# Gated delta attention with a feed-forward layer: where a head's strengths are applied, how often its keys are stored, and the order of the projections' work

**Profile.** One profiled execution on the slowest core, in us unless ns is written; L12 is line 12 of the kernel. 1 busy time (PEld: TensorE's weight loads), 2 busy tenths in 40 slices (PEclk: granted clock), 3 DMA queues, 4 the chain that ended last, 5 costly groups with the idle time before them and its releaser, 6 DMA issues.

```text
span 745.4 us, 16363 instructions; the slowest of 8 cores (722.9 to 745.4 us)
## 1 busy us (share of the span) xinstructions
PE 632.5 (85%) x6062; PEld 456.0 (61%) x6062; DVE 509.4 (68%) x1299; ACT 318.7 (43%) x983; POOL 417.8 (56%) x490
## 2 busy tenths in 40 slices
PE   3967787737889999999999999999998979799963
PEld 1433343325667777778778677776676656568653
DVE  3487868574447767757757768767777768756394
ACT  1566666542536554454444445444344433221100
POOL 7175848484267467667677677676384836441000
PEclk8999799976899999999999999999999999999996
DMA  8267999989552363263353242242121210070000
GB/s 251 65 171 221 218 224 207 198 207 339 202 179 92 109 200 114 72 199 123 106 197 111 91 157 86 72 157 80 65 87 58 87 57 2 2 310 3 0 1 7
DMA packets 57315, 95.50 MB, mean 128 GB/s; under 512 B 3570, under 2 KB 38259, under 8 KB 54804
## 3 DMA queue, kind: packets, MB, share of 16 engines
q1 hardware_dynamic: 55220, 90.78, 38.1%
q10 hardware_dynamic: 2016, 3.67, 4.1%
HBM read 65.83 MB, written 27.82 MB: 126 GB/s over the span
## 4 chain that ended last, share of the span: by engine, by line
PE 53%; DVE 10%; issue 4%; ACT 3%; POOL 2%; DVEq 0%; POOLq 0%
PE ps L695 18%; PE ps L690 5%; PE ps L680 4%; PE ps L737 4%; PE ps L701 3%; PE ps L758 2%; PE ps L706 2%; PE ps L719 2%; PE ps L743 2%; DVE p_top L1567 2%; DVE p_zw L1573 2%; DVE p_gp L1027 2%; PE ps L884 1%; ACT p_cols L920 1%; PE ps L1417 1%
## 5 line engine op out<-in xcount | busy, mean ns | idle before, releaser
L1190 POOL TENSOR_TENSOR p_wd<-p_wd,p_rows 128x128 f32<-128x128 f32 (+2 forms) x95 | 107.7, 1133 | 69.1 <-DVE p_wd L1027 69.1
L695 PE MATMUL ps<-p_wd,p_gp 128*128 128x128 f32 x672 | 112.3, 288 | 3.4 <-POOL p_wd L1190 3.4
L920 ACT ACTIVATE p_rows<-ps 128x256 f32<-128x256 f32 x128 | 51.5, 403 | 148.5 <-PE ps L680 148.5
L194 PE MATMUL ps<-p_xT,p_w 128*128 128x512 f32 (+1 forms) x256 | 104.7, 566 | 11.1 <-DVE p_y L271 6.2
L1027 DVE TENSOR_TENSOR p_gp<-ps,keep_mn 128x256 f32<-128x256 f32 x224 | 102.0, 491 | 6.8 <-PE ps L690 6.8
L271 DVE SCALAR_TENSOR_TENSOR p_y<-ps,p_cw,p_y 128x511 f32<-128x511 f32 (+2 forms) x144 | 79.1, 605 | 33.8 <-ACT p_y L218 33.5
L695 PEld LDWEIGHTS ps<-p_wd,p_gp 128*128 128x128 f32 x672 | 89.5, 192 | 17.9 <-issue 9.9
L194 PEld LDWEIGHTS ps<-p_xT,p_w 128*128 128x128 f32 x256 | 49.9, 208 | 68.2 <-issue 51.6
L1190 POOL TENSOR_TENSOR p_state<-p_state,p_decay 128x512 f32<-128x512 f32 x60 | 77.1, 1284 | 6.9 <-DMA p_decay<-scratch_ac 6.9
L1027 DVE TENSOR_TENSOR p_u<-ps,p_ru 128x128 f32<-128x128 f32 x128 | 37.2, 291 | 56.1 <-PE ps L695 54.9
L1190 POOL TENSOR_TENSOR p_ru<-p_rows 128x128 f32<-128x128 f32 x128 | 60.8, 476 | 23.1 <-ACT p_kt L920 22.3
(11 more groups left out here) (191 smaller groups left out, 1283.3 us busy)
## 6 DMA issues: line engine op xcount, KB each, us to landing
p_decay<-scratch_ac SPq DMA_DIRECT2D x15, 1024.0 KB, 5.5
p_w<-wpack SPq DMA_DIRECT2D x16, 512.0 KB, 12.1
p_ia<-scratch_ia SPq DMA_DIRECT2D x14, 512.0 KB, 3.7
p_ke<-scratch_ke SPq DMA_DIRECT2D x14, 512.0 KB, 4.6
scratch_ia<-p_ia SPq DMA_DIRECT2D x3, 2048.0 KB, 24.4
scratch_ke<-p_ke SPq DMA_DIRECT2D x3, 2048.0 KB, 19.2
p_strength<-scratch_beta ACTq DMA_DIRECT2D x14, 256.0 KB, 9.3
p_kk<-scratch_kk SPq DMA_DIRECT2D x14, 256.0 KB, 4.9
```

The costliest lines, as they stand in the source:

```text
L194: mm = nc.tensor.matmul(ps[:, u % BANKS, 0:n], w[hg % 2][:, what, k, hh, :], xT[:, k, lo:S], start=(k == 0), stop=(k == KT - 1))
L695: return nc.tensor.matmul(out, lhsT, rhs, start=False, stop=True, skip_group_check=True)
L920: copy = lambda o, i: nc.scalar.activation(o, i, ACT.Copy)
L1190: mul = lambda o, a, b: nc.gpsimd.tensor_tensor(o, a, b, ALU.mult)
```

**Old kernel.**

| what | before |
| --- | --- |
| median of 3 runs | 748.32 us |
| profiled execution, its own time | 747.26 us |
| its span on the slowest core | 745.4 us |
| busy over the span | PE 85%, DVE 68%, ACT 43%, POOL 56% |
| projections, 20 to 160 us of the span: busy | PE 106.7 us, DVE 103.4 us |
| granted TensorE clock, in steps of 20 us from 20 to 160 us | 0.99, 0.91, 0.91, 0.83, 0.98, 0.93, 0.84 |
| 300 to 400 us: busy | PE 94.3 us, DVE 69.7 us, ACT 47.2 us |
| DMA busy share, 80 to 160 us | 0.93 to 1.06 |

**Reference program.**

```python
q, k, v = (silu(dwconv_causal(x @ W.T, taps)) for ...)     # 4 taps, 16 heads of 128
k = k * SCALE
a    = sigmoid(x @ Wa.T + ba)                # decay of each channel
beta = sigmoid(x @ Wb.T + bb)                # strength, one number per token and head

def step(St, inp):                           # St: 128 x 128 per head
    kt, qt, vt, at, bt = inp
    err = einsum('bhij,bhj->bhi', St, kt) - vt
    Sn  = at[..., None] * St - (bt[..., None] * err)[..., None] * kt[:, :, None, :]
    return Sn, einsum('bhij,bhj->bhi', Sn, qt)

o = layernorm(out) * sigmoid(x @ Wg.T) @ Wo.T
x = layernorm(x + o)
x = layernorm(x + ternary_ffn_with_top_102_of_1024(x))
```

**Modification.** Keys are no longer multiplied by their strength. SiLU of the keys writes straight into `ke`; the tiles `kk` of the projections, their stores and loads and the broadcasts of strengths are gone. Strengths are laid out as a table `sc` with one column per leaf (row: a group, slot, head; in the slots of the second kind the product of the two strengths of a pair), and both writes of the recurrence's leaf, `first` and `u`, take their column as a scalar operand (`scalar_tensor_tensor` in place of `tensor_tensor`). The recurrence's `kk` is copied from `ke` by ScalarE, once a chunk. In the projections `y` has six tiles, ScalarE makes the last taps of head h+1 before the SiLUs of head h, the decays' units come after the second head of a group instead of the first, and inverse decays, leaf decays and GpSimd's products move by one head.

```diff
-    y = [sb(f"y{i}", [P, S]) for i in range(3)]
+    y = [sb(f"y{i}", [P, S]) for i in range(6)]
-    ORDER = [(K, 0), (V, 0), (Q, 0), (A, 0), (A, 1), (A, 2), (A, 3), (K, 1), (V, 1), (Q, 1), (K, 2), ...
+    ORDER = [(K, 0), (V, 0), (Q, 0), (K, 1), (V, 1), (Q, 1), (A, 0), (A, 1), (A, 2), (A, 3), (K, 2), ...
...
-            sp.wait_ge(sig["silu"], 3 * last + 1)
-            out("kk", kk)
...
+                dst = ke[hg % 2][:, :, 0, :, hh] if what == K else vr[hg % 2][:, :, :, hh]
+                ins = nc.scalar.activation(dst, src.rearrange("p (m t) -> p m t", t=LEAF), ACT.Silu)
...
         for h in range(H):
-            for what in (K, V, Q):
-                if h >= 1:
-                    silu(what, h - 1)
-                last_tap(what, h)
-            if h >= 1 and h + 1 < H:
-                act.wait_ge(sig["kt"], h)
-                act.dma_start(strength[(h + 1) % 2][:, :], scratch["beta"][h + 1:h + 2, :].broadcast_to([P, S]))...
+            if h + 1 < H:
+                last_tap(K, h + 1)
+                last_tap(V, h + 1)
+            silu(K, h)
+            silu(V, h)
+            if h + 1 < H:
+                last_tap(Q, h + 1)
+            silu(Q, h)
             if h % HG == 0:
                 for n in range(h, h + HG):
                     ... Exp of unit (A, n)
...
-            nc.gpsimd.tensor_tensor(ke[par][:, :, 0, :, hh], kk[par][:, :, :, hh],
-                                         strength[h % 2][:, :].rearrange("p (m t) -> p m t", t=LEAF), ALU.mult)
...
+    def scales_in(sp):
+        sp.dma_start(sc[:, :], scratch["beta"].rearrange("g r h m -> (g r h) m")).then_inc(sig["consts"], 16)
...
+            pe.wait_ge(sig["kk"], n + 1)          # in prepare(m), ahead of the products with kk
...
+            if s == 0:                            # in by_rows(m), ScalarE
+                if n >= 2:
+                    act.wait_ge(sig["gb_mm"], LEAVES * (n - 1))
+                    act.wait_ge(sig["gx_mm"], n - 1)
+                copy(kk[n % 2][:, :, :, :].rearrange("p g (l t) h -> p (g l) (t h)", t=LEAF),
+                     ke[n % 2][:, :, :, 0:LEAF, :].rearrange("p g l t h -> p (g l) (t h)")).then_inc(sig["kk"], 1)
...
+        scaled = lambda o, a, m, b: nc.vector.scalar_tensor_tensor(out=o, in0=a, scalar=sc[:, m:m + 1], in1=b, op0=ALU.mult, op1=ALU.mult)
-                mul(first[:, :], pk, rows[:, l, 0, :]).then_inc(sig["first"], 1)
+                scaled(first[:, :], pk, m, rows[:, l, 0, :]).then_inc(sig["first"], 1)
-                mul(u[:, l, :], pk, ru[:, l, :]).then_inc(sig["u"], 1)
+                scaled(u[:, l, :], pk, m, ru[:, l, :]).then_inc(sig["u"], 1)
```

More of the change, by code:

```diff
@@ L75, in project @@
     beta, valid = sb("beta", [H, S]), sb("valid", [H, S])
-    strength = [sb(f"strength{i}", [P, S]) for i in two]
+    factors = sb("factors", [H, 2, LEAF, STEPS])
     nones = sb("nones", [P, P])
-    y = [sb(f"y{i}", [P, S]) for i in range(3)]
+    y = [sb(f"y{i}", [P, S]) for i in range(6)]
     ex = [sb(f"ex{i}", [P, S]) for i in range(HG)]
@@ L93, in project @@
     A, K, V, Q = range(4)
-    ORDER = [(K, 0), (V, 0), (Q, 0), (A, 0), (A, 1), (A, 2), (A, 3), (K, 1), (V, 1), (Q, 1), (K, 2), (V, 2), (Q, 2), (K, 3), (V, 3), (Q, 3)]
-    sig = signals(sem, "p1_", "x_in projected beta_mm beta_exp beta_step beta nba beta_out ones zeroed a_exp ia y tap conv silu kt pr g_mm ke pair j4 al vr d_step ac ac_mm ac_ev ac_out cio", "w_in strength stored")
+    ORDER = [(K, 0), (V, 0), (Q, 0), (K, 1), (V, 1), (Q, 1), (A, 0), (A, 1), (A, 2), (A, 3), (K, 2), (V, 2), (Q, 2), (K, 3), (V, 3), (Q, 3)]
+    sig = signals(sem, "p1_", "x_in projected beta_mm beta_exp beta_step beta nba factors beta_out ones zeroed a_exp ia y tap conv silu pr g_mm ke pair j4 al vr d_step ac ac_mm ac_ev ac_out cio", "w_in stored")
     NX = 16 * 6
@@ L131, in sync @@
         hooks["masks"](sp)
[L132 to L136, removed]
+        sp.wait_ge(sig["factors"], 3)
+        for q in range(GROUPS):
+            sp.dma_start(scratch["beta"][q].rearrange("r h m -> h r m"),
+                         factors[HG * q:HG * q + HG, :, :, :].rearrange("h b t m -> h (b t) m")).then_inc(sig["beta_out"], 16)
+        sp.wait_ge(sig["beta_out"], 16 * GROUPS)
+        hooks["scales"](sp)
         for hg in range(GROUPS):
@@ L215, in last_tap @@
             act.wait_ge(sig["projected"], unit(what, h) + 1)
-            if n - 2 > 0:
-                act.wait_ge(sig["silu"], n - 2)
-            nc.scalar.activation(y[n % 3][:, 0:m], ps[:, bank(what, h), lo:lo + m], ACT.Identity,
+            if n - 5 > 0:
+                act.wait_ge(sig["silu"], n - 5)
+            nc.scalar.activation(y[n % 6][:, 0:m], ps[:, bank(what, h), lo:lo + m], ACT.Identity,
                                       bias=cw[:, h, at + 4:at + 5], scale=cw[:, h, at + 3:at + 4]).then_inc(sig["y"], 1)
@@ L224, in silu @@
             act.wait_ge(sig["conv"], n + 1)
-            src = y[n % 3][:, 0:OUT if what == Q else S]
+            src = y[n % 6][:, 0:OUT if what == Q else S]
             if what == Q:
@@ L229, in silu @@
                 if hh == 0 and what == K:
[L230 to L233, removed]
+                    act.wait_ge(sig["zeroed"], 4)
+                    if 48 * (hg // 2 - 1) + 48 > 0:
+                        act.wait_ge(sig["stored"][hg % 2], 48 * (hg // 2 - 1) + 48)
+                dst = ke[hg % 2][:, :, 0, :, hh] if what == K else vr[hg % 2][:, :, :, hh]
+                ins = nc.scalar.activation(dst, src.rearrange("p (m t) -> p m t", t=LEAF), ACT.Silu)
             ins.then_inc(sig["silu"], 1)
+        for what in (K, V, Q):
+            last_tap(what, 0)
         for h in range(H):
-            for what in (K, V, Q):
-                if h >= 1:
-                    silu(what, h - 1)
-                last_tap(what, h)
-            if h >= 1 and h + 1 < H:
-                act.wait_ge(sig["kt"], h)
-                act.dma_start(strength[(h + 1) % 2][:, :], scratch["beta"][h + 1:h + 2, :].broadcast_to([P, S])).then_inc(sig["strength"][(h + 1) % 2], 16)
+            if h + 1 < H:
[6 more added lines that the diff above has]
+            silu(Q, h)
             if h % HG == 0:
@@ L263, in vector @@
         dve.wait_ge(sig["beta_step"], 2)
-        nc.vector.scalar_tensor_tensor(out=beta[:, :], in0=beta[:, :], scalar=SCALE * SCALE, in1=valid[:, :],
+        nc.vector.scalar_tensor_tensor(out=factors[:, 0].rearrange("h t m -> h m t"), in0=beta[:, :].rearrange("h (m t) -> h m t", t=LEAF),
+                                            scalar=SCALE * SCALE, in1=valid[:, :].rearrange("h (m t) -> h m t", t=LEAF),
                                             op0=ALU.mult, op1=ALU.mult).then_inc(sig["beta"], 1)
@@ L268, in tap @@
             n, at = 3 * h + what - K, 5 * (what - K)
-            src, dst, back = ps[:, bank(what, h), :], y[n % 3], TAPS - 1 - k
+            src, dst, back = ps[:, bank(what, h), :], y[n % 6], TAPS - 1 - k
             out, old = (dst[:, 0:OUT], src[:, k:k + OUT]) if what == Q else (dst[:, back:S], src[:, 0:S - back])
@@ L290, in inverse_decays @@
                 dve.wait_ge(sig["zeroed"], 4)
-                if 64 * (hg // 2 - 1) + 64 > 0:
-                    dve.wait_ge(sig["stored"][par], 64 * (hg // 2 - 1) + 64)
+                if 48 * (hg // 2 - 1) + 48 > 0:
+                    dve.wait_ge(sig["stored"][par], 48 * (hg // 2 - 1) + 48)
                 if 3 * (hg - 2) + 3 > 0:
@@ L322, in vector @@
             tap(Q, h, 1)
-            if hh < 2:
-                inverse_decays(HG * hg + 2 * hh)
+            if hh in (1, 2):
+                inverse_decays(HG * hg + 2 * hh - 2)
             dve.wait_ge(sig["tap"], 6 * h + 6)
             tap(Q, h, 0)
[L327 to L330, removed]
+            if hh in (1, 2):
+                inverse_decays(HG * hg + 2 * hh - 1)
+            if hh == 0 and hg > 0:
+                leaf_decays(hg - 1)
         partner_keys(H - 2)
+        leaf_decays(GROUPS - 1)
         partner_keys(H - 1)
-        leaf_decays(GROUPS - 1)
     def gpsimd(pool):
@@ L338, in gpsimd, with pair_products @@
         mul = lambda o, a, b: nc.gpsimd.tensor_tensor(o, a, b, ALU.mult)
-        def decayed_keys(h):
+        nc.gpsimd.memset(factors[:, 1, 1:LEAF:PAIR], 0.0).then_inc(sig["factors"], 1)
+        pool.wait_ge(sig["beta"], 1)
+        for t in range(0, LEAF, PAIR):
+            mul(factors[:, 1, t], factors[:, 0, t], factors[:, 0, t + 1]).then_inc(sig["factors"], 1)
+        pool.wait_ge(sig["zeroed"], 4)
+        def pair_products(h):
             hg, hh = divmod(h, HG)
@@ L403, in gpsimd @@
             if h >= 1:
-                decayed_keys(h - 1)
+                pair_products(h - 1)
             if hh == 0 and hg > 0:
                 values(hg - 1)
-            if hh == 1 and hg > 0:
+            if hh == 2 and hg > 0:
                 chunk_decays(hg - 1)
-            if hh == 2:
+            if hh == 3:
                 products(hg)
-            if hh == 3:
                 output_decays(hg)
```

(32 more changed lines are left out.)

23 lines of the change are left out of this document (6 added, 17 removed).

**Estimate beforehand.** A ring between ScalarE and VectorE was taken to bound the projections, PE (94% busy) the recurrence. Terms: 748.3 - 16 - 1.6 + 0.8 + 4 = 735.5 us, range 727 to 745.

**After the run.** Faster: a run takes 2.8% less time than it did.

The changed kernel took 721.76 us (median of 4 runs, 719.84 to 729.96) against 747.75 us of the kernel before beside it (4 runs, 740.35 to 780.36). The ratio is 0.9719, 95% interval 0.9664 to 0.9774: faster by 2.8%. Now and then an execution of any of these kernels takes some per cent longer, with some of its cores at a lower granted clock (770.13 us further down, and by its length 780.36 us here), and the ratios leave such executions out. The profiled execution took 721.82 us, its slowest core's span was 720.0 us. The table has the medians of the eight cores (and their range) in the profiled execution of each kernel; the first leaf is taken to start with VectorE's first instruction of the recurrence (`p_z<-p_vr`).

The account below looks back on a forecast made before the run.

Parts of the forecast that it names:

- Half of VectorE's idle time, 16 us, comes back: Projections: of VectorE's 33.5 us idle for ScalarE's last tap, about half returns, 16 us, as PE then becomes the limit.
- one ring: Projections: taps of head h+1 start only when ScalarE's SiLU has emptied head h's three tiles; VectorE idles 33.5 us.
- busy sums: Projections, 20 to 160 us: PE busy 106.7 us, DVE 103.4; the 140 us cannot shrink below PE's 107.
- GpSimd's multiplications are off the path but for the last head: Projections: of GpSimd's 25.0 us of multiplications by strengths, only the last head's lie on the path, 1.6 us.
- The queues get lighter, at no price: DMA queues, nearly full from 80 to 160 us, get lighter; a sixth less of loads brings the recurrence nothing.
- The way from the last tap to the first leaf gets 1.6 us shorter: End of the projections: the last head's GpSimd multiplication by strengths leaves the path, saving 1.6 us.
- The copy of the keys costs 0.8 us once, the slower writes 4 us: Recurrence: ScalarE's copy delays only the first chunk, 0.8 us; of 12.8 us more DVE work a third shows, 4 us.
- The fear that TensorE's clock stays near 0.85 when it works without pauses: Strongest opposite case: projections return only 5 us, slower writes show in full, about 759 us; slower by over 2% given 0.06.

**Why the prediction missed the size.**

The prediction had the direction and put the gain in the right stage, but gave 735.5 us with a range of 727 to 745, and 721.76 us were measured. Part of that is its base: it started from 748.3 us; by the ratio the gain is 2.8% (interval 2.3 to 3.4%), where it had summed up 12.8 us, 1.7%. Most of the rest is the projections: it had 16 us for them, and they gave 24.8 us at the median core.

**The main cause.** Before, a group of four heads took 35 us because VectorE waited for ScalarE's last tap twice a group (6.6 and 1.9 us in one of them), as three convolution tiles allowed no more; with the strengths as scalars but this order kept, it still took 34.6 us. With six tiles and the last taps a head ahead, two other things set the time of the third and fourth group. GpSimd's multiplication of keys by strengths, 1.56 us a head, stood in front of the product that TensorE needs in the middle of its projections; and ScalarE waited for stores before it might write a buffer again, while the DMA queues, with broadcasts of strengths and two copies of the keys, worked at a share near 1. So with the new order and the old strengths the first two groups took 26.5 and 30.2 us on most cores, the other two 33 to 42 us. The whole change took all three away, and the groups take 26.3, 29.7, 29.7 and 29.8 us. Strengths as scalars with the projections' old order gave a ratio of 0.992; the new order with the old strengths gave 0.997; both together gave 0.972. The parts multiplied would give 0.989, so most of the gain exists only when both are there.

**Half of VectorE's idle time, 16 us, comes back.** This is the step that failed: 16 us stood for all that the projections give back, and they gave 24.8 us at the median core. The prediction weighed one ring against busy sums and took a half. The first group got 9.4 us shorter, the second and third 5.3 us each, the fourth 2.4 us and, with its waits for stores, which had set the cores' last taps 8.7 us apart, up to 10 us. It also read the waits as 1.9 us a head; the trace has them once a group, beside one of 3.7 to 6.6 us, and the total of 33.5 us, from which it took the half, is right. The half itself was a guess that came out close, 17.3 us on the slowest cores; what it left out is on the same engine. From 19 us to its last tap VectorE's time fell from 145.3 to 117.9 us there, 27.4 us, nearly all of it in three parts: 17.3 of idle time before taps, 3.7 of idle time before the inverse decays (in the code a wait for the stores of an earlier group), and 6.2 us because the inverse decays themselves took 647 ns instead of 1032. VectorE's groups of instructions from 19 to 165 us before, then from 19 to 138 us after:

```profile
L271 DVE SCALAR_TENSOR_TENSOR p_y<-ps,p_cw,p_y 128x511 f32<-128x511 f32 (+2 forms) x144 | 79.1, 605 | 33.8 <-ACT p_y L218 33.5
L297 DVE TENSOR_SCALAR p_ia<-p_ex 128x512 f32<-128x512 f32 x16 | 16.5, 1032 | 3.8 <-issue 3.8
```

```profile
L272 DVE SCALAR_TENSOR_TENSOR p_y<-ps,p_cw,p_y 128x511 f32<-128x511 f32 (+2 forms) x144 | 78.7, 603 | 16.5 <-ACT p_y L216 16.1
L298 DVE TENSOR_SCALAR p_ia<-p_ex 128x512 f32<-128x512 f32 x16 | 10.3, 647 | 0.1
```

**GpSimd's multiplications are off the path but for the last head.** Wrong. In the old order they were hidden behind the ring; in the new one they are the next limit, because the matmul on GpSimd's product stands between TensorE's projections, and in the traces those behind it wait with it. With the new order and the old strengths TensorE waited 31.4 us on the slowest core for GpSimd's products of pairs; with 14 of the 16 broadcasts left out too it still waited 35.9 us and the third and fourth group still took about 35 us; with the multiplication cut to a 128th it waited 18.1 us, a group came to 30.0 us where no store was awaited, and the kernel to a ratio of 0.992.

**The queues get lighter, at no price.** The sum gave this no time. With the new order and all the traffic ScalarE waited 5 to 19 us, by core, for stores of a buffer to land, and the cores' last taps lay 10 us apart. Without the broadcasts ScalarE waited for none and they lay 1.2 us apart. A part of GpSimd's work and a part of the traffic were each taken away by itself; both from the new order together only in the changed kernel, which also drops a store of keys.

**The way from the last tap to the first leaf gets 1.6 us shorter.** With strengths as scalars alone it got 1.0 us shorter up to the first write of `first` (13.2 to 12.2 us), though VectorE's first instruction of the recurrence came 2.9 us sooner (10.3 to 7.4 us): TensorE's last matmuls of the projections were not done. The whole change made it longer, 13.3 us instead of 10.3 up to that first instruction, since the new order puts GpSimd's decay products behind the last head but one, so that the last values end 8.7 us behind the last tap and not 5.6. The timeline of GpSimd on the page's core after the change shows the queue of work:

```profile
133.20 1.13 POOL L353 TENSOR_TENSOR p_pr<-p_ke 128x256 f32<-128x256 f32 x1
134.29 2.49 POOL L339 TENSOR_TENSOR p_ia<-p_ia 128x512 f32<-128x512 f32 x2
136.86 2.47 POOL L339 TENSOR_TENSOR p_j<-p_ia 128x512 f32<-128x512 f32 x2
...
140.85 1.12 POOL L353 TENSOR_TENSOR p_pr<-p_ke 128x256 f32<-128x256 f32 x1
141.93 2.48 POOL L339 TENSOR_TENSOR p_vr<-p_vr,p_ia 128x512 f32<-128x512 f32 x2
144.37 1.25 POOL L339 TENSOR_TENSOR p_vr<-p_vr,p_j 128x512 f32<-128x512 f32 x1
```

The last tap is done at 136.9 us, the product that `ke` needs starts at 140.85, the values end at 145.6. That this order costs those 3 us was read from the traces and not tried by itself.

**The copy of the keys costs 0.8 us once, the slower writes 4 us.** Right in kind, both too high. From VectorE's first instruction of the recurrence to the first write of `first` it takes 3.3 us instead of 3.1, so the copy costs some 0.2 us there. The writes took 349 to 353 ns instead of 291, 15 us of VectorE's time, of which under 3 us show in the first eleven chunks: with tensor_tensor put back and the copy kept, the chunks had their old times to 0.1 us.

**The fear that TensorE's clock stays near 0.85 when it works without pauses.** The opposite: from 20 to 120 us the granted clock was 1.00 in the changed kernel, where TensorE was busy for 86.3 us and never waited longer than 1.6 us, and 0.83 to 0.99 before, where it was busy for 78.8 us and waited up to 4.7 us at a time. The Trainium skill, "TensorE: Matmul & The Clock Gate", part 1, says that the clock gate follows how busy the engine is; the trace agrees.

**What to carry to other kernels.**

When a stage repeats with a period longer than any engine's work, list everything that would hold the same period if the first limit went, in-order waits of an engine for a side engine's small product above all; taking away one of several limits that lie close together shows little in the kernel's time. Look then at the groups one by one: with the new order alone the first two were already short. Give an off-path engine a time only after asking who waits for its result in program order once the stage is faster. And measure parts alone before giving one of them up: here each part alone was worth 0.3 and 0.8%, both 2.8%.

**What the runs showed of the hardware.**

A `scalar_tensor_tensor` of 128x128 with its scalar from a tile and one input in PSUM took 349 to 353 ns, the `tensor_tensor` on the same operands 290 to 291. The Trainium skill, "VectorE: DVE Perf Modes", section "The TRN2 errata", has 120 cycles and one per element at 0.96 GHz for an operation from PSUM, which would make 258 ns by the page's table, an estimate; both forms measured above it. The same section's fit for a `tensor_tensor` in fp32, 151 cycles and one per element, would make 291 ns, an estimate too, and the `tensor_tensor` here meets it.

VectorE's inverse decay (128x512) took 0.64 us with no GpSimd instruction beside it and 1.73 us beside GpSimd's multiplication of keys. The timeline of the kernel before, VectorE, then GpSimd:

```profile
97.83 0.64 DVE L297 TENSOR_SCALAR p_ia<-p_ex 128x512 f32<-128x512 f32 x1
...
110.73 1.73 DVE L297 TENSOR_SCALAR p_ia<-p_ex 128x512 f32<-128x512 f32 x1
```

```profile
110.39 1.54 POOL L348 TENSOR_TENSOR p_ke<-p_kk,p_strength 128x512 f32<-128x512 f32 x1 [1.19 <-ACT p_kk L233]
```

In the last chunks single cores lose some 5 us in a chunk, in every kernel and on changing cores: on core 2 of the changed kernel two chunks took 41.4 and 42.9 us, on core 0 the same two took 36.8 and 37.0. The stretches of core 2, the chunk before them and those two:

```profile
508.00:543.00 35.00, 33.48 (x434) 24.34 (x432) 26.91 (x78) 15.17 (x54) 22.19 (x29) 1.00 0.20 69
543.00:585.00 42.00, 36.46 (x439) 26.57 (x440) 32.84 (x87) 15.19 (x55) 22.45 (x31) 0.96 0.16 58
585.00:625.00 40.00, 34.40 (x408) 24.79 (x406) 30.74 (x81) 12.45 (x43) 20.36 (x26) 0.91 0.01 1
```

The granted clock falls to 0.96 and 0.91, and TensorE is busy 87 and 86% of these stretches after 96% of the one before. The fall is not what comes first. In the timeline of core 2 VectorE's product `p_wd` of two tiles takes 4.39 us, while GpSimd works without a pause from 564.0 to 571.2 us, and TensorE then waits 3.44 us for VectorE; its granted clock is 1.00 until the end of that wait, 0.50 from 573 to 575 us and 1.00 again from 576 us. The last line is the same `p_wd` on core 0:

```profile
566.99 4.39 DVE L1036 TENSOR_TENSOR p_wd<-p_u,p_rows 128x128 f32<-128x128 f32 x1
569.72 1.51 POOL L1200 TENSOR_TENSOR p_pb<-p_pb,keep_dd 128x128 f32<-128x128 f32 x4
572.03 0.89 PE L864 MATMUL ps<-keep_ident,p_wd 128*128 128x128 f32 x3 [3.44 <-DVE p_pq L1037]
```

```profile
605.56 0.79 DVE L1036 TENSOR_TENSOR p_wd<-p_u,p_rows 128x128 f32<-128x128 f32 x1
```

Over the last three chunks that can be counted, on all cores of the eight profiled kernels, 66 of 192 took some 5 us too long. Each of the 66 has one `p_wd` of 4.4 to 4.7 us and a wait of TensorE of 3.4 to 3.7 us; none of the other 126 has either. Why the same product ends behind one instruction of GpSimd on core 0 and only behind GpSimd's next pause on core 2 stays open. Since the time is that of the slowest core, such a chunk decides which core that is, 5 to 11 us of spread that no part of the change touches.
